# A two-layer multimodal block on one core: scan products and weight low parts on GpSimd, and a new order of work between the scan and the attention heads

**Trace summary.** The page is one execution under the profiler, slowest core; times in us unless marked ns, Lnnn a source line. Parts: engine busy times, 40 slices in busy tenths (PEclk is TensorE's granted clock), DMA queues, the critical chain, the costliest instruction groups (busy, mean ns, idle before and its releaser), DMA issues.

```text
span 707.4 us, 9058 instructions
## 1 busy us (share of the span) xinstructions
PE 612.6 (87%) x2893; PEld 456.2 (64%) x2900; DVE 519.8 (73%) x1011; ACT 328.0 (46%) x634; POOL 366.7 (52%) x324
## 2 busy tenths in 40 slices
PE   5967658788475779999999899999999889999996
PEld 4523324333253568877878688788888667787785
DVE  4799999799887668787898779976786475344322
ACT  2943445434061564448635585355544553333331
POOL 1035555566106767777668667677856222222222
PEclk9979989899788899999999999999999999999998
DMA  9300000040100000000000000200000201110001
GB/s 310 141 2 0 0 0 1 0 178 0 60 0 1 0 1 1 0 1 2 0 1 1 1 1 0 92 0 1 1 1 2 62 26 34 56 46 23 1 1 59
DMA packets 8061, 19.65 MB, mean 28 GB/s; under 512 B 1416, under 2 KB 4872, under 8 KB 7248
## 3 DMA queue, kind: packets, MB, share of 16 engines
q1 hardware_dynamic: 7936, 18.73, 7.7%
q0 software_dynamic: 80, 0.36, 0.2%
HBM read 18.04 MB, written 1.05 MB: 27 GB/s over the span
## 4 chain that ended last, share of the span: by engine, by line
PE 49%; DVE 30%; issue 12%; POOL 4%; ACT 3%; DMA 1%; POOLq 0%; DVEq 0%; SPq 0%; ACTq 0%
PE ps L336 16%; DVE work L999 6%; PE ps L651 6%; PE ps L538 6%; PE ps L561 5%; PE ps L570 5%; POOL work L1309 4%; DVE hs L1151 3%; PE ps L528 2%; PE ps L548 2%; DVE rr L1127 2%; PE ps L355 2%; PE ps L637 1%; DVE stage L1145 1%; ACT work L810 1%
## 5 line engine op out<-in xcount | busy, mean ns | idle before, releaser
L1309 POOL TENSOR_TENSOR work<-work,bcz 128x1024 f32<-128x1024 f32 x31 | 78.1, 2520 | 81.9 <-DVE work L999 81.9
L810 ACT ACTIVATE work<-ps,hs,rq 128x256 f32<-128x256 f32 x128 | 71.1, 559 | 101.0 <-DVE hs L1156 98.8
L1375 POOL TENSOR_TENSOR rK<-work,rK 128x512 fp32r<-128x512 f32 (+1 forms) x28 | 36.1, 1288 | 96.2 <-ACT rK L858 96.2
L336 PE MATMUL ps<-rA 128*128 128x512 f32 (+1 forms) x304 | 78.9, 393 | 1.1 <-DVE x L1172 1.1
L1344 POOL TENSOR_TENSOR work<-work 128x512 f32<-128x512 f32 x64 | 66.7, 1042 | 22.7 <-ACT work L803 22.2
L1151 DVE TENSOR_REDUCE hs<-ps 128x2 f32<-128x512 f32 x64 | 44.0, 688 | 40.6 <-PE ps L538 40.1
L397 PE MATMUL ps<-work,nwin 128*128 128x512 f32 x128 | 68.3, 662 | 5.6 <-DVE stage L981 4.1
L999 DVE TENSOR_TENSOR_SCAN work<-ps,work 128x1024 f32<-128x1024 f32 x32 | 72.9, 2280 | 0.0
L1364 POOL TENSOR_TENSOR work<-work,hs 128x512 f32<-128x512 f32 x64 | 66.5, 1040 | 11.8 <-DVE hs L1161 11.8
L748 ACT ACTIVATE ps<-ps,nacol 128x1020 f32<-128x1020 f32 x32 | 34.7, 1084 | 79.6 <-PE ps L422 79.6
L570 PE MATMUL ps<-G,work 128*128 128x256 f32 x256 | 67.1, 385 | 2.0 <-DVE work L1167 1.6
(11 more groups left out here) (216 smaller groups left out, 1311.9 us busy)
## 6 DMA issues: line engine op xcount, KB each, us to landing
bcz<-in_moe SPq DMA_DIRECT2D x14, 384.0 KB, 3.2
stage<-in_w SPq DMA_DIRECT2D x2, 1024.0 KB, 9.6
G<-in_Wo SPq DMA_DIRECT2D x1, 2048.0 KB, 9.5
stage<-in_Wq SPq DMA_DIRECT2D x1, 2048.0 KB, 7.8
x<-in_x SPq DMA_DIRECT2D x1, 1024.0 KB, 7.5
cstage<-in_Wk SPq DMA_DIRECT2D x1, 1024.0 KB, 10.0
stage<-in_WvT SPq DMA_DIRECT2D x1, 1024.0 KB, 4.8
out<-work SPq DMA_DIRECT2D x4, 256.0 KB, 2.2
```

What stands on the lines that cost most here:

```text
L336: last = pe.matmul(out, a, r, start=(n == 0), stop=(n == len(terms) - 1))
L810: act.activation(Pb[n % 4][:, qt, :], ps[:, n % 2, qt * S:qt * S + S], ACT.Exp, bias=hs[:, n % 4, 2 + qt:3 + qt], scale=rq[:, (n // GRP) % ...
L1309: pool.tensor_tensor(hC[t % HC], hb[t % 2], Cs, ALU.mult).then_inc(s["hc_done"], 1)
```

**Timings so far.**

| stretch, us of the span | PE busy | DVE busy | ACT busy | POOL busy |
|---|---|---|---|---|
| whole span, 707.4 | 612.6 (87%) | 519.8 (73%) | 328.0 (46%) | 366.7 (52%) |
| 45 to 180 (scan, tiles 1 to 31) | 101.9 | 125.5 | 55.0 | 80.6 |
| 180 to 240 (between scan and heads) | 38.0 | 47.6 | 21.5 | 22.0 |
| 260 to 270 (heads) | 10.0 | 7.7 | 4.5 | 6.6 |

**Computes.**

```python
x = x + tanh(g_xattn[0]) * mamba(ctx_1024, _layernorm(x), ...)     # conv, softplus, selective scan
    # dA = exp(delta*A); state = state*dA + (delta*u)*B; y = sum_n state*C; y = (y + D*u) * silu(z)
x = x + tanh(g_ffn[0]) * bitlinear_ffn(_layernorm(x), w1, w2)      # ternary weights, int8 rows, gelu twice
x = x + tanh(g_xattn[1]) * attention(_layernorm(x), ctx_1024, Wq, Wk, Wv, Wo, gq, gk)
    # q = rms(xn@Wq)*gq, k = rms(ctx@Wk)*gk, 16 heads of 128, softmax(q k / sqrt(128)) v, @ Wo
x = x + tanh(g_ffn[1]) * moe(_layernorm(x), ...)                   # 8 experts, 2 chosen, 2 shared
```

**Change tried.** In the scan, every fourth tile's `dbu` product is made by GpSimd (from a copy in SBUF that ScalarE takes of the PSUM operand), the ring `hb` has three tiles, and the low parts for the second half of the channels (two subtractions for delta, two for delta*u) are GpSimd's. Wo's load moves behind the scan, since the third `hb` tile and the copy lie in its place; Wk's load moves ahead of Wq's. The high parts of Wk are made by ScalarE in scan tiles 25 and 27, those of Wq right after the scan. The low parts of both are made by GpSimd in twelve pieces of 512 columns. The order between scan and heads is a list of its own for each engine (`FILL`); the first two key pieces have a PSUM bank of their own, the first LayerNorm ahead of attention is made per half (`c_ln`, `c_xn`, `c_lnT`), and the second batch's row statistics and quantising come after the first heads begin. ScalarE's table for gelu and that for exp are loaded ahead of their use.

```diff
+HB = 3
+def by_pool(t):
+    return t % 4 == 3
...
-    "f_stat0": -13.15, "f_norm0": -12.9, "f_quant0": -12.4, "f_xqT0": -11.15, "f_up0": -10.53, ...
-    "G0": -9.4, "w_low0": -11.04, "keys0": -3,
+    "f_stat1": 5.9, "f_norm1": 6.15, "f_quant1": 6.5, "a_stat1": 15.48, "a_xn1": 16,
...
+def fill(us):
+    return 6.1 + (us - 38) / 4.87
+FILL = {
...
+    "pool": [("w_low", 0, 2.5), ("w_low", 1, 3.7), ("w_low", 2, 4.9), ("f_stat", 0, 6.2), ("f_norm", 0, 7.5), ("piece", 0, 8.6), ("piece", 1, 9.7),
+             ("w_low", 3, 10.7), ("w_low", 4, 11.9), ("w_low", 5, 13.1), ("w_low", 6, 14.3), ("piece_pow", 0, 15.6), ("f_peak", 0, 17.2),
...
-        hb = [work[:, i * T:(i + 1) * T] for i in (4, 5)]
+        Gf = G[:, :, :].rearrange("p h o -> p (h o)")
+        hb = [work[:, i * T:(i + 1) * T] for i in (4, 5)] + [Gf[:, 0:T]]
+        ucopy = Gf[:, T:2 * T]
...
+            sp.wait_ge(s["dlo_done"], 12)
+            sp.dma_start(Wkr, d["Wk"]).then_inc(s["ld_wk"], 16)
             sp.wait_ge(s["wq_done"], 5)
             sp.dma_start(Wqr, d["Wq"]).then_inc(s["ld_wq"], 16)
+            sp.wait_ge(s["hc_done"], ST + 1)
+            sp.dma_start(Gf, d["Wo"]).then_inc(s["ld_wo"], 16)
...
# PE, in the scan's loop
-                    pe.wait_ge(s["dbu_done"], t)
+                    if by_pool(t - 1):
+                        pe.wait_ge(s["ucopied"], pool_tiles(t))
+                    else:
+                        pe.wait_ge(s["dbu_done"], t - pool_tiles(t))
...
+                bank = 6
+                if p < 2:
+                    bank = KEYS_BANK
+                    pe.wait_ge(s["raw_done"], p)
...
# ACT, in the scan's loop
+                if t + 1 < ST and by_pool(t + 1):
+                    act.wait_ge(s["ubc_done"], t + 2)
+                    act.copy(ucopy, both_banks(UBC_BANK)).then_inc(s["ucopied"], 1)
...
+                if t in (25, 27):
+                    act.wait_ge(s["ld_wk"], 16)
+                    c_ = slice(512 * (t - 25), 512 * (t - 25) + 1024)
+                    act.copy(WkH[:, c_], Wkr[:, c_]).then_inc(s["wkh"], 1)
...
# DVE, in the scan's loop
-                if t + 1 < ST:
+                if t + 1 < ST and not by_pool(t + 1):
                     dbu(t + 1)
...
-                if t >= 2:
-                    dve.wait_ge(s["hc_done"], t - 1)
-                dve.tensor_tensor_scan(hb[t % 2], dA[t % 2], dBu[t % 2], 0.0, ALU.mult, ALU.add).then_inc(s["scan_done"], 1)
+                if t >= HB:
+                    dve.wait_ge(s["hc_done"], t - HB + 1)
+                dve.tensor_tensor_scan(hb[t % HB], dA[t % 2], dBu[t % 2], 0.0, ALU.mult, ALU.add).then_inc(s["scan_done"], 1)
...
-                if t in (10, 12):
-                    soft_lo(4 + (t - 10) // 2)
...
+            def c_ln(i):
+                dve.wait_ge(s["x2_done"], i + 1)
+                stats(range(i, i + 1), "aln", 3 * i)
...
# POOL, in the scan's loop and behind it
+            def low_delta(part):
+                half = part - 4
...
+                pool.tensor_tensor(past_first(XD[o_, 2 + half, :]), past_first(dlt[1][r_, :]),
+                                   past_first(XD[r_, 2 + half, :].bitcast(F32)), ALU.subtract).then_inc(s["dlo_done"], 1)
...
+                if t + 2 < ST and by_pool(t + 2):
+                    pool.wait_ge(s["ucopied"], pool_tiles(t + 3))
+                    pool.wait_ge(s["scan_done"], t + 1)
+                    pool.tensor_tensor(dBu[(t + 2) % 2], ucopy, Bs, ALU.mult).then_inc(s["dbu_pool"], 1)
...
+                if t in (10, 13):
+                    low_delta(4 + t // 13)
+                if t in (12, 15):
+                    low_du(4 + t // 15)
...
+            def w_low(n):
+                if n == 0 or n > 8:
+                    g = 0 if n == 0 else n - 8
+                    c_ = slice(512 * g, 512 * g + 512)
+                    pool.wait_ge(s["wkh"], g // 2 + 1)
+                    pool.tensor_tensor(WkL[:, c_], Wkr[:, c_], WkH[:, c_].bitcast(F32), ALU.subtract).then_inc(s["wkl"], 1)
+                else:
+                    g, k = divmod(n - 1, 2)
+                    c_ = slice(512 * g, 512 * g + 512)
+                    pool.wait_ge(s["wqh"], 2 * k + g // 2 + 1)
+                    pool.tensor_tensor(WqL[:, k, c_], Wqr[:, 2048 * k + 512 * g:2048 * k + 512 * g + 512], WqH[:, k, c_].bitcast(F32),
+                                       ALU.subtract).then_inc(s["wql"], 1)
```

More of the change, by code:

```diff
@@ L47, with pool_tiles @@
 HC = 4
+HB = 3
+def by_pool(t):
+    return t % 4 == 3
+def pool_tiles(t):
+    return sum(by_pool(i) for i in range(t))
+KEYS_BANK = 4
 GRP = 4
@@ L83, in plan @@
     for k in range(16 * B):
[L84 to L87, removed]
+        yield from at(k, k, "piece")
         yield from at(k, k, "piece_T", "piece_pow", "scores", "head_max", "probs_T", "values", "project_out")
[L89 to L92, removed]
+    for b in range(1, B):
+        t, lag = (3, AT["second"] - 1) if b == 1 else (16 * (b - 1), AT["second"])
+        for name in ("f_stat", "f_norm", "f_quant"):
+            yield AT[name + "1"] if b == 1 else t + AT[name], name, b
+        yield t + AT["f_xqT"], "f_xqT", b
         for a in range(2):
             for name in ("f_up", "f_square", "f_peak", "f_scale", "f_scale2", "f_round", "f_hT", "f_down"):
[L95 to L98, removed]
+                yield t + AT[name] + lag * a, name, 2 * b + a
+        for name in ("a_stat", "a_xn", "a_lnT"):
+            yield 16 * (b - 1) + AT[name + "1" if b == 1 and name != "a_lnT" else name], name, b
+    for b in range(B - 1):
+        yield from at(16 * b + 15, b, "m_stat", "m_xn", "m_T", "m_route", "m_pick", "m_weight", "m_spread", "m_cwT")
     for name in ("m_stat", "m_xn", "m_T", "m_route", "m_pick", "m_weight", "m_spread", "m_cwT"):
         yield END + AT[name + "3"], name, B - 1
[L101 to L106, removed]
     yield END - 2, "w_split", 0
@@ L131, in in_order @@
     after = AFTER.get(engine, {})
-    for _, name, k in sorted(((t + after.get(name, 0), name, k) for t, name, k in plan() if name in mine), key=lambda e: e[0]):
+    first = {(name, k): fill(us) for name, k, us in FILL[engine]}
+    events = [(t + after.get(name, 0), name, k) for t, name, k in plan() if name in mine and (name, k) not in first]
+    for _, name, k in sorted(events + [(t, name, k) for (name, k), t in first.items()], key=lambda e: e[0]):
         mine[name](k)
@@ L424, in _, with gated_T @@
                 last.then_inc(s["dbc_done"], 1)
-            for t in range(ST - NSUM_LAG, ST):
+            def gated_T(et, b):
+                for lh in range(2):
+                    last = pe.transpose(ps[:, b, lh * DM + et * P:lh * DM + et * P + P],
+                                        yg[:, et, b * S + lh * P:b * S + lh * P + P], ident[:, :])
+                last.then_inc(s["yT_done"], 1)
+            for t in range(ST - NSUM_LAG, ST - 1):
                 nsum(t)
@@ L429, in _, with yT @@
             pe.wait_ge(s["yg_done"], 1)
[L430 to L437, removed]
+            for b in range(B):
+                gated_T(0, b)
+            nsum(ST - 1)
+            def yT(b):
+                pe.wait_ge(s["yg_done"], b + 2)
+                gated_T(1, b)
             free = {6: ("yevac", 3), 7: ("yevac", 5)}
@@ L446, in f_xqT @@
                 pe.wait_ge(s["fq"], b + 1)
-                take(7, "fqT_evac", b + 1)
+                bank = 7 if b else 5
+                if b:
+                    take(7, "fqT_evac", b + 1)
                 for k in range(2):
                     for i in range(2):
-                        last = pe.transpose(ps[:, 7, :].bitcast(BF16)[:, k * S + i * P:k * S + i * P + P],
+                        last = pe.transpose(ps[:, bank, :].bitcast(BF16)[:, k * S + i * P:k * S + i * P + P],
                                             xq[:, i, k * P:k * P + P], identb[:, :])
@@ L487, in value_out, with c_lnT @@
                     for a in range(2):
-                        last = pe.matmul(ps[:, 4 + n % 2, a * DM:(a + 1) * DM], WvT[:, 2 * n + a, :], G[:, 2 * n + a, :],
+                        last = pe.matmul(ps[:, n % 2, a * DM:(a + 1) * DM], WvT[:, 2 * n + a, :], G[:, 2 * n + a, :],
                                          start=True, stop=True)
                     last.then_inc(s["G_done"], 1)
+            def c_lnT(i):
+                pe.wait_ge(s["axn"], i + 1)
+                take(7, "axTL", i + 1)
+                for k in range(2):
+                    last = pe.transpose(ps[:, 7, k * S + i * P:k * S + i * P + P], xn[:, i, k * P:k * P + P], ident[:, :])
+                last.then_inc(s["axT_done"], 1)
             def a_lnT(b):
                 pe.wait_ge(s["axn"], 2 * b + 2)
-                take(7, "axTL", b + 1)
+                take(7, "axTL", b + 2)
                 for k in range(2):
@@ L504, in piece @@
                 tt = kind % 2
-                take(6, "raw_done", p + 1)
+                bank = 6
[3 more added lines that the diff above has]
+                else:
```

(87 more changed lines are left out.)

77 lines of the change are left out of this document (41 added, 36 removed).

**Forecast.** VectorE was taken to bound the scan, and no engine to be full between scan and heads. Gains of 12 and 20 us less 3 given back made 29 us: 680 us forecast, range 667 to 694.

**Outcome.** Change in run time: -0.85%.

The changed kernel took 703.22 us in the median (702.36 to 705.34), the kernel before 709.59 us beside it: a ratio of 0.9915 (95% interval 0.9891 to 0.9938), 6.4 us faster. 680 us had been forecast, 29 us faster, with a range of 667 to 694 us; the measured time lies above it. The profiled execution of after is its slowest, 705.34 us. Its first scan began at 45.3 us, in the profiles of this study anywhere from 42.9 to 45.3 us whichever kernel it was, so that its stretches are compared by their lengths and not by the clock of the span.

The account below looks back on a forecast made before the run.

Parts of the forecast that it names:

- Scan, 12 us: In the scan: work moves from full VectorE to GpSimd, which the ring of three only partly absorbs; 12 us gained.
- the 19 us taken off VectorE: In the scan: eight products, 9.8 us, and four subtractions, about 9 us, leave VectorE; 19 us gained at most.
- the slower one: In the scan: around tiles 10 to 16 GpSimd becomes slower than VectorE; the ring of three absorbs only part.
- Between scan and heads, 20 us: From last product by C to first head's maximum: 46 us in place of 66.7, 20 us gained.
- some 33 us: Between scan and heads: VectorE's remaining work after losing Wq's low parts, Wk's split and the second batch's first quantising.
- 46 us: Between scan and heads: the stretch's forecast length, VectorE's rest with the chain through other engines, in place of 66.7 us.
- GpSimd's "room": Between scan and heads: GpSimd, busy 22 us of 60, can take twelve subtractions at 1.05 us, 12.6 us.
- Given back, 3 us: Among the heads: second batch's up-projections, 0.63 us a matmul, move where TensorE has no idle time; about 3 us lost.
- The way to slower: GpSimd sets the scan's pace, no gain there; fixed orders hold queues, deferred work costs 5 us: 714 us; slower 0.05.

**Why the prediction was wrong.**

The main cause of the 6.4 us: the scan became about 11 us shorter, and the new order behind it lost about 5 us. With the scan's part alone in the kernel before it took 698.45 us beside 709.03; with the new order alone, on the old scan, 714.48 us. 29 us had been forecast, as 12 in the scan, 20 between scan and heads, and 3 given back. The first term held; the second and third failed.

- **Scan, 12 us: right.** Eight products and four subtractions left VectorE, which was full there, for GpSimd, which had room. From the first scan's start to the last one's it takes 117.3 us in place of 130.8: of the 19 us taken off VectorE 13.5 came through. As forecast, GpSimd became the slower one for a while: from 87 to 125 us it had hardly a pause, and VectorE's waits in the scan came to 8.5 us in place of 4.5. Two microseconds are lost again at the scan's end, where GpSimd finishes 4.7 us behind the last scan in place of 2.7. Alone this part is worth 10.6 us.
- **Between scan and heads, 20 us: the step that failed first.** I read 66.7 us up to the first head's maximum (of its scores, where the heads begin) from the chain of waits; that piece was the second head's, and the first comes 62.3 us after the last scan. Then I set VectorE's work there at some 33 us and allowed 13 us, which I read from no row, for the chain through the other engines: 46 us. The stretch became 58.0 us, with VectorE busy 42.1 us (46.7 before) and idle 15.9. GpSimd's "room" for the weights' low parts was no room: while it made its squares and Wq's low parts, five VectorE operations on two columns took 0.51 to 1.2 us in place of 0.16 to 0.23 us, and quantising the first batch, which stands in the chain, took 8.1 us in place of 3.3. With GpSimd held until the quantising was done, it took 3.3 us and the kernel 699.11 us, 4.1 us less. Even then the stretch was 54.1 us and VectorE's work 40.1 us, so the collision is not all that the 33 and the 46 us had wrong. The Trainium skill ("SBUF — State Buffer", "Who interferes with whom") says that VectorE and GpSimd share a pair of SBUF ports under an exclusive lock, that an operation with two SBUF inputs contends there with a GpSimd instruction that reads SBUF, that tensor_scalar can contend when it runs in a mode with two ports, and that tensor_reduce never does on this chip. The trace agrees as far as it shows: tensor_scalar and scalar_tensor_tensor rows rose to 0.51 to 1.2 us while GpSimd ran, the reduction stayed at 0.69 us. In which mode the tensor_scalar rows ran no row shows.
- **Given back, 3 us: mis-sized by a factor of four.** I priced only the matmuls that move among the heads, and took TensorE to have no idle time there from a window of 10 us (260 to 270 us); in the twelve heads after the first it was idle 7.2 us before the change. These twelve heads took 73.2 us in place of 61.3, 11.9 us more: TensorE busy 59.4 us in place of 54.1, at a mean granted clock of 0.88 in place of 0.97, and idle 13.8 in place of 7.2 us. The whole chain of the second batch's first network, from row statistics to the rounding, now stands between the first heads on every engine. This alone, put into the kernel before, made it 721.2 us beside 710.1 and the first head no earlier: the old order had these steps in gaps in which they were free.
- **Putting them back does not undo it.** In the changed kernel the same steps ahead of the first head shortened the twelve heads to 65.8 us but moved the first head from 58.0 to 62.1 us behind the scan, 702.56 us in all. The places given to them in the new order lie in the chain. The 4.5 us that the twelve heads still took more than before are not explained.
- **The way to slower** that I named (no gain in the scan, queues held by the fixed orders, 5 us for the deferred work: 714 us) was half right: the deferred work cost 5 us and more. What it had wrong is that the scan would lose its gain.

The 11.9 us of the twelve heads are 5.3 us more busy time of TensorE, for 303 matmuls in place of 300, and 6.6 us more idle time. How far the half clock (1.2 GHz in place of 2.4) makes the first part was not tested apart from the waits. By windows of 1 us it lies at about 226.1 to 236.4, 250.0 to 253.5 and 263.7 to 267.1 us, each time shortly behind a wait of TensorE, of 3.9, 1.6 and 2.0 us; behind another wait of 2.0 us, up to 240.4 us, the clock stayed full. Nor was it shown why the chain behind the quantised rows keeps its length when other engines' parts of it move: with the scan's last products on VectorE (702.4 us) and with WvT loaded early (702.99 us) nothing was gained.

**What to carry to other kernels.**

Work taken off an engine pays where that engine is full, as in the scan; in a stretch where no engine is full, follow the chain and price the step that ends each wait, not the busy time alone. Room on an engine is not free where small operations of the chain run beside it; here that cost 4.1 us. An earlier milestone (here the first head) is no gain until the next saturated stretch begins earlier: compare the kernels at the point from which they run alike. And before deferring work out of a stretch, ask whether it lay there in a gap: if it did, it was free, and it will not be free where it goes.

**What was not expected of the hardware.**

GpSimd's subtraction of 512 columns took 1.28 us and not the 1.04 us of the squares from which I had priced it; the product by C over 512 columns, also with two different inputs, took 1.27 us (groups by shape of after, 164.8 to 222.9 us):

```profile
L1436 POOL TENSOR_TENSOR rA<-stage,rA 128x512 fp32r<-128x512 f32 x8 | 10.1, 1280 | 0.0
L1471 POOL TENSOR_TENSOR work<-work 128x512 f32<-128x512 f32 x7 | 7.2, 1039 | 1.3 <-ACT work L882 1.2
...
L1419 POOL TENSOR_TENSOR work<-work,bcz 128x512 f32<-128x512 f32 x2 | 2.5, 1267 | 0.0
```

The square reads one tile twice. For twelve subtractions that is 12 x 0.24 = 2.9 us more of GpSimd's time than priced. Beside GpSimd's instructions of 1.26 us, a VectorE operation of two columns took up to 1.2 us; the quantising, with six operations slowed, took 4.8 us more (8.1 less 3.3).
